# Turning the quantised weight blocks by transposing DMAs instead of TensorE and ScalarE

### What is the reference?

```python
def weight_quant(w):
    scale = 1.0 / jnp.clip(jnp.mean(jnp.abs(w)), 1e-05, None)
    return jnp.clip(jnp.round(w * scale), -1, 1) / scale
def bit_linear(x, w, g):
    xn = rms_norm(x, g)
    xq = ste(xn, activation_quant(xn))
    wq = ste(w, weight_quant(w))
    return xq @ wq.T
...
y = bit_linear(x, gate_w, gate_norm_w)          # gate_w: 2816 x 512
gate, up = jnp.split(y, 2, axis=-1)
h = gate * jax.nn.sigmoid(gate) * up
return bit_linear(h, down_w, down_norm_w)       # down_w: 512 x 1408
...
x = x + _L0_xattn_ref(_layernorm(x, axis=-1), ctx_512, ...)
x = x + _L0_ffn_ref(_layernorm(x, axis=-1), ...)             # the experts
x = x + _L1_xattn_ref(_layernorm(x, axis=-1), ctx_512, ctx_512)
x = x + _L1_ffn_ref(_layernorm(x, axis=-1), ...)             # ternary weights
```

### What does the change do?

The four TensorE turns, their PSUM bank and the ScalarE copy of each job are gone. SP issues four transposing DMAs for job b-1 in body b, after its load for job b and ahead of its store of tile b-3; each takes one 128 x 128 bf16 block of `wq` straight to its place in `gateT` or `downT`. VectorE, before it overwrites the intermediate and then `wq`, waits for the transposing DMAs of two jobs ago where it waited for TensorE's turn of two jobs ago, and SP waits for all of them at the end of the block.

```diff
--- before.py
+++ after.py
@@ -889,7 +889,6 @@
         GB = bank("G")
         HB = [bank("H0"), bank("H1")]
         YB = [bank("Y0"), bank("Y1")]
-        WB = bank("W", BF16)
 
         steps = sem("steps")
         ld_xg = [sem("ld_xg0"), sem("ld_xg1")]
@@ -898,7 +897,8 @@
         x_t, x_e, h_done, silu_done, g_done, g_t, g_e, y_done, y_e = (
             sem(k) for k in ("x_t", "x_e", "h_done", "silu_done", "g_done", "g_t", "g_e", "y_done", "y_e"))
         stored = [sem("stored0"), sem("stored1")]
-        wq_r, wq_m, wq_done, wq_t, wq_e = (sem(k) for k in ("wq_r", "wq_m", "wq_done", "wq_t", "wq_e"))
+        wq_r, wq_m, wq_done = (sem(k) for k in ("wq_r", "wq_m", "wq_done"))
+        wq_e = [sem("wq_e0"), sem("wq_e1")]
         ld_ids = [sem(f"ld_ids{k}") for k in range(4)]
 
         def run(body):
@@ -918,6 +918,13 @@
                 need(sp, ld_ids[i % 4], 16 * (i // 4))
                 row = sp.value_load(m["start"][0:1, i:i + 1], min_val=0, max_val=ZERO_ROW)
                 sp.dma_start(ids[:, i, :], table[bass.ds(row, P), :]).then_inc(ld_ids[i % 4], 16)
+
+            def turned(n):
+
+                sp.wait_ge(wq_done, n + 1)
+                for c in range(4):
+                    dst = gateT[:, c, n * P:(n + 1) * P] if n < GATE_TILES else downT[:, n - GATE_TILES, c * P:(c + 1) * P]
+                    sp.dma_start_transpose(dst, wq[:, n % 2, c * P:(c + 1) * P]).then_inc(wq_e[n % 2], 16)
 
             for i in range(4):
                 entries(i)
@@ -934,6 +941,8 @@
                         sp.dma_start(wst[:, p, :].rearrange("p (t n) -> p t n", n=P),
                                      down_w[:, bass.ds((b - GATE_TILES) * P, P)].rearrange("(t p) n -> p t n", p=P)
                                      ).then_inc(ld_wst[p], 16)
+                if 0 < b <= GATE_TILES + IC:
+                    turned(b - 1)
                 if stage(b, 3):
                     sp.wait_ge(y_e, b - 2)
                     sp.dma_start(slots_out[bass.ds((b - 3) * P, P), :], y[:, 1 - p, :]).then_inc(stored[1 - p], 16)
@@ -943,6 +952,8 @@
             sp.dma_start(slots_out[(SLOT_TILES - 1) * P:, :], y[:, (SLOT_TILES - 1) % 2, :]
                          ).then_inc(stored[(SLOT_TILES - 1) % 2], 16)
             sp.wait_ge(ld_ctx, 16)
+            for q in range(2):
+                sp.wait_ge(wq_e[q], 64 * len(range(q, GATE_TILES + IC, 2)))
             for p in range(2):
                 sp.wait_ge(stored[p], 16 * len(range(p, SLOT_TILES, 2)))
 
@@ -982,12 +993,6 @@
                         last = pe.matmul(HB[1 - p][:], xT[:, 1 - p, c, :], at(W13T, e, c), start=(c == 0),
                                          stop=(c == HC - 1))
                     last.then_inc(h_done, 1)
-                if job:
-                    pe.wait_ge(wq_done, b + 1)
-                    need(pe, wq_e, b)
-                    for c in range(4):
-                        last = pe.transpose(WB[:, c * P:(c + 1) * P], wq[:, p, c * P:(c + 1) * P], identb[:])
-                    last.then_inc(wq_t, 1)
                 if stage(b, 2):
                     pe.wait_ge(g_e, b - 1)
                     need(pe, y_e, b - 2)
@@ -1016,13 +1021,6 @@
                     act.wait_ge(h_done, b)
                     need(act, g_done, b - 1)
                     act.activation(sg[:], HB[1 - p][:, 0:FF], ACT.Silu).then_inc(silu_done, 1)
-                if job:
-                    act.wait_ge(wq_t, b + 1)
-                    src = WB[:, 0:H]
-                    if job == "gate":
-                        act.copy(gateT[:, :, bass.ds(b * P, P)], src.rearrange("p (c n) -> p c n", c=HC)).then_inc(wq_e, 1)
-                    else:
-                        act.copy(at(downT, b - GATE_TILES), src).then_inc(wq_e, 1)
 
             run(body)
 
@@ -1048,7 +1046,7 @@
                     dve.tensor_scalar(wr[:], wst[:, p, :], m["wscale"][:, k:k + 1], ROUND, ALU.mult,
                                       ALU.add).then_inc(wq_r, 1)
                     dve.wait_ge(wq_r, b + 1)
-                    need(dve, wq_t, b - 1)
+                    need(dve, wq_e[p], 64 * j)
                     dve.tensor_scalar(wr[:], wr[:], -ROUND, 1.0, ALU.add, ALU.min).then_inc(wq_m, 1)
                     dve.wait_ge(wq_m, b + 1)
                     dve.tensor_scalar(wq[:, p, :], wr[:], -1.0, None, ALU.max).then_inc(wq_done, 1)
```

### Where does the old version spend its time?

How to read it: one execution, slowest core, us unless ns; L and a number is a source line. 1 busy time by engine, 2 the same in 40 slices (tenths; PEclk the granted TensorE clock), 3 DMA queues, 4 the chain that set the end, 5 groups by cost and what they waited for, 6 DMA issues and landing times. The chain is left out here.

```text
span 966.3 us, 17203 instructions
## 1 busy us (share of the span) xinstructions
PE 884.0 (91%) x5680; PEld 477.5 (49%) x5680; DVE 587.2 (61%) x1300; ACT 421.8 (44%) x642; POOL 340.4 (35%) x519
## 2 busy tenths in 40 slices
PE   5999999999999819999999999568889999999997
PEld 4566676676674414555545544323334444444443
DVE  1377788788787523334444422133599999998862
ACT  4223333334333203222233321313568888887853
POOL 1001212212212321111111110661479877666662
PEclk9999999999998869999999999979999999999999
DMA  9222232233231233444444421761312211000000
GB/s 319 83 69 89 79 100 91 78 100 90 79 99 47 88 103 105 126 128 130 127 125 131 132 88 54 142 94 16 45 23 47 45 35 24 24 13 14 23 23 34
DMA packets 63815, 78.77 MB, mean 82 GB/s; under 512 B 16169, under 2 KB 35241, under 8 KB 63729
## 3 DMA queue, kind: packets, MB, share of 16 engines
q1 hardware_dynamic: 54976, 59.01, 19.0%
q0 software_dynamic: 8752, 18.65, 10.2%
HBM read 58.45 MB, written 18.79 MB: 80 GB/s over the span
## 5 line engine op out<-in xcount | busy, mean ns | idle before, releaser
L982 PE MATMUL e_H<-W13T,e_xT 128*128 x312 | 141.9, 598 | 0.0
L955 POOL DMA_INDIRECT e_xg<-rows_in,e_ids x39 | 38.4, 985 | 197.2 <-PE e_X L975 189.2
L1595 DVE TRANSPOSE_TENSOR_REDUCE c_part<-c_S 128x64 f32<-128x2048 f32 x32 | 74.0, 2313 | 40.9 <-PE c_S L1342 40.9
L982 PEld LDWEIGHTS e_H<-W13T,e_xT 128*128 128x128 f32 x312 | 56.8, 192 | 57.2 <-issue 57.0
L1059 DVE SCALAR_TENSOR_TENSOR e_g<-e_H,e_ids,e_sg 128x256 f32<-128x256 f32 x39 | 18.9, 484 | 107.2 <-ACT e_sg L1018 104.7
L996 PE MATMUL e_Y<-W2T,e_gT 128*128 x156 | 75.2, 604 | 1.9 <-DVE e_y L1064 1.4
L1294 POOL TENSOR_TENSOR c_hg<-c_h,c_g 128x512 f32<-128x512 f32 (+1 forms) x48 | 60.5, 1261 | 15.3 <-DVE c_h L1661 15.2
L540 PE MATMUL a_F<-R 128*128 128x512 f32 x128 | 63.4, 641 | 1.9 <-DVE R L740 1.9
L1502 ACT ACTIVATE c_PT<-c_S 128x2048 f32<-128x2048 f32 x32 | 60.2, 1882 | 10.8 <-PE c_S L1353 10.8
L1018 ACT ACTIVATE e_sg<-e_H 128x256 f32<-128x256 f32 x39 | 14.9, 383 | 111.8 <-PE e_H L982 111.8
L734 DVE RECIPROCAL a_inv<-a_N 128x512 f32<-128x512 f32 x16 | 53.7, 3358 | 12.1 <-PE a_N L521 12.1
(11 more groups left out here) (235 smaller groups left out, 1828.9 us busy)
## 6 DMA issues: line engine op xcount, KB each, us to landing
a_wn<-in_L_ffn_W SPq DMA_DIRECT2D x48, 256.0 KB
slots_out<-e_y SPq DMA_DIRECT2D x39, 256.0 KB, 2.0
a_absn<-in_L_ffn_gate_w SPq DMA_DIRECT2D x16, 352.0 KB, 3.1
e_wst<-in_L_ffn_gate_w SPq DMA_DIRECT2D x22, 256.0 KB, 3.5
rows_in<-a_xn SPq DMA_DIRECT2D x16, 256.0 KB, 2.0
out<-CTX SPq DMA_DIRECT2D x16, 256.0 KB, 2.0
X<-in_x SPq DMA_DIRECT2D x1, 3584.0 KB, 19.2
a_absn<-in_L_ffn_down_w SPq DMA_DIRECT2D x16, 176.0 KB, 3.3
```

Of the source, the lines that this page charges most:

```text
L955: pool.indirect_dma_start(out=xg[:, b % 2, :], out_offset=None, in_=rows_in, in_offset=bass.IndirectOffsetOnAxis(ap=ids[:, b, 0:1].bitcast ...
L982: last = pe.matmul(HB[1 - p][:], xT[:, 1 - p, c, :], at(W13T, e, c), start=(c == 0), stop=(c == HC - 1))
L1595: dve.tensor_reduce(part[:, b % 2, :, s, :], S[:].rearrange("p (g n q) -> p g n q", g=4, q=SLOT), AX.X, ALU.max, apply_transpose=True).the ...
```

### How fast was the old version?

| what | value |
|---|---|
| time, median of 3 runs | 968.03 us (966.87 to 968.84) |
| profiled execution: its own time, its span | 968.07 us, 966.3 us |
| busy: PE (TensorE), PEld (weight loads) | 884.0 us (91%), 477.5 us |
| busy: DVE (VectorE), ACT (ScalarE), POOL (GpSimd) | 587.2, 421.8, 340.4 us |
| DMA over the span | 78.77 MB, 82 GB/s mean |
| `e_wst` load, issue to landing | 3.5 us median, 256 KB |
| the four turns' ScalarE copy (L1023, L1025) | 33 copies of 580 ns |

### Did it help?

Change in run time: +4.2%.

The changed kernel takes 1009.15 us (median; 1003.62 to 1012.30) against 967.58 us: 1.0422 times the time before, 95% interval 1.0374 to 1.0470. It is slower by about 42 us. The profiled execution has a span of 1007.0 us (966.3 before), with its own time 1009.76 us.

A forecast was written before the change was run, and what follows sets the result against it. The prediction took TensorE to bound the kernel where the change acts, provided no other engine becomes slower than a body. Its sum was 968 - 9 (turns) - 3 (start) = 956; it predicted 957 us, range 953 to 1030.

The forecast's parts named there:

- the price of the issue: On SP, four transposing DMAs per body: at up to twice a plain DMA's 0.43 us issue each, they hide.
- the likeliest case: The transposing DMAs hide in SP's remaining 3.3 us per body; kernel faster by over 0.2%, chance 0.55.
- SP's other work: On SP, from its store to the end of its load issue: 2.49 us of a 5.80 us body.
- The other side: A transposing DMA takes over 0.83 us on SP or the DMA engines; at 1.3 us, 1021 us; slower, chance 0.40.
- the stated range: Kernel time predicted between 953 and 1030 us, the upper part for transposing DMAs that take over 0.83 us.
- What TensorE saves: In the expert bodies, a job's turns cost TensorE 0.29 us; over 31 bodies 9.0 us leave the time.
- At the start: TensorE no longer waits 6.23 us for the first quantised block; 3 us of that counted as gain.
- The DMA engines: Over the expert bodies they were 0.42 busy, said to leave the same room for the transposing DMAs as SP.

### Why was the prediction wrong?

**The main cause.** The kernel became 42 us slower because each of the 132 transposing DMAs occupied SP for 1.23 us. Four per body made SP's part of a body 7.20 us, against the 6.09 us that TensorE's body had taken. With one transposing DMA of 128 x 512 per job instead of four of 128 x 128, the same bytes turned by the same means, the kernel took 956.4 us, 1.4% less than the original beside it (970.1 us), where the change as made took 4.2% more.

**The step that failed** is the size of one term: the price of the issue. I argued from the nearest row, a plain load's issue of 0.43 us, that a transposing one at up to twice that would hide in SP's idle time, which had room for 0.83 us each (twice 0.43 is 0.86, so even that bound was a little over the room). It takes 1.23 us, 2.9 times the plain load's. Four take 4.94 us where I counted 3.3 free. That one number turned a forecast gain of 1% into a loss of 4%. The trace before had no transposing DMA, so the plain one was no bound on it, and the likeliest case should not have rested on it. Nor was 0.43 us the top of the plain ones: the 64 DMAs of 2 KB to `a_lowrow` took SP 0.59 us each (median) in the same trace.

**A second size was read from an unusual body.** SP's other work was put at 2.49 us per body. In the body that I read, the table entries' DMA took 0.93 us; in the next it took 0.35, and SP's work came to 1.90 us (479.78 to 481.68):

```profile
474.77 0.93 SPq L920 DMA_DIRECT2D e_ids<-table  x1
...
480.86 0.35 SPq L920 DMA_DIRECT2D e_ids<-table  x1
```

With 1.90 us the room would have been 0.98 us per transposing DMA, still less than the 1.23 that it takes.

**The other side was the right one.** The prediction named this as the strongest way to be slower, with the mechanism that the traces then showed: at 1.3 us per issue, a body of 7.7 us, late loads, VectorE's in-order queue holding TensorE, and 1021 us. Measured were 1.23 us, 7.2 us when nothing else was in the way, and 1009 us. SP's other work came out as 2.26 us: less than 2.49, but more than 1.90, in the main because the tile store, issued right behind the transposing DMAs, took 0.58 us (median) instead of 0.33. SP's bodies averaged about 7.4 us because 7 of 29 were 0.6 to 1.3 us longer. The measured time lies in the stated range, on the side to which I gave 0.40; that was too little for a term that no row measured.

**What TensorE saves was right, but could not be seen.** A job costs TensorE 0.28 to 0.29 us, as forecast: with one transposing DMA per job the bodies take 5.81 us against 6.09. At the start the forecast was 3 us; with that kernel the fourth tile comes 16.41 us behind the first instead of 21.14, so it was 4.7 us, some 0.9 of it the turns of three jobs at 0.29 us each. In the change as made this is hidden: with TensorE's turns put back beside the four DMAs the kernel took 1010.2 us, the same as without them.

**The DMA engines were not the limit.** Their share rose from 0.42 to 0.45 over the expert bodies, and the weight loads landed sooner after their issue (2.8 us against 3.5). With 132 plain DMAs of the same blocks to the same places, which leave the weights unturned, the kernel took 952.1 us. With the weight loads and tile stores issued by ScalarE, all 132 transposing DMAs unchanged on SP, the time fell to 966.2 us. So it is the time in which SP issues, and not the transfers, that was short. Nor was it the clock: over the expert bodies (374 to 558 us) the granted clock was 0.98 in the change as made, and 1.00, the upper level (2.4 GHz), in the kernel with TensorE's turns put back, which was as slow. The Trainium skill, page "DMA: Bandwidth & Descriptors", section "Rules for kernel authors", says of spreading DMAs over several issuing engines that it only saves sequencer issue time; here that time was the limit, and the trace agrees with 43 us.

### What carries over to other kernels?

Work moved to a DMA queue is paid twice: by the transfer, and by the issuing engine's time per instruction. Add up the second over a body and set it against the slowest engine's body: here 2.26 + 4.94 = 7.20 us against 5.80. Read several bodies for it, as a single one can be an odd one. An instruction that no row shows has no price yet: give the case in which it is dear its full chance. If it is too much, put more data into one instruction before giving up the idea; here four blocks in one transposing DMA cost SP as much as one block did. The Trainium skill says in the same section to coalesce many small transfers into one large one; this case agrees, with 4.94 us against 1.22 us of SP per job.

### What did the runs show of the hardware?

A transposing DMA from SBUF to SBUF took SP 1.23 us (median) for a bf16 block of 128 x 128 and 1.22 us for 128 x 512; from issue to landing it took 2.6 and 3.6 us. A plain DMA of a 128 x 128 bf16 block from SBUF to SBUF took SP 0.60 us (median, four in a row), where the 256 KB weight load took 0.42 us. A 256 KB tile store took SP 0.33 us (median) in the kernel before and 0.58 us right behind the transposing DMAs. In 7 of 29 bodies of the changed kernel SP's part was 0.6 to 1.3 us longer, at no fixed place: a weight load 1.23 us instead of 0.42, or the four transposing DMAs 6.00 us instead of 4.94, or once the register load ahead of the entries' DMA. The kernel before has such cases too (an entries' DMA of 0.93 us instead of 0.35), where SP's idle time took them up: that body was 6.09 us long, like the others. What they come from was not tried.
